# Passage from attention to feed-forward: last group's norm tile by tile, context sum from ScalarE's passes, folded factors

**Profile.** How to read it: one execution, slowest core, us unless ns; L and a number is a source line. 1 busy time by engine, 2 the same in 40 slices (tenths; PEclk the granted TensorE clock), 3 DMA queues, 4 the chain that set the end, 5 groups by cost and what they waited for, 6 DMA issues and landing times.

```text
span 364.8 us, 5628 instructions
## 1 busy us (share of the span) xinstructions
PE 340.1 (93%) x1985; PEld 240.8 (66%) x1985; DVE 282.3 (77%) x628; ACT 227.4 (62%) x321; POOL 63.5 (17%) x105
## 2 busy tenths in 40 slices
PE   0899899999999789988989999999999999999996
PEld 0667586788777223473567777777777779876555
DVE  3758968768875456588999999899989998638763
ACT  1244344254341656666799888888888889556462
POOL 3380101001001000071122200422242223001000
PEclk9989999999999999999999999999999999999999
DMA  5600000011100152200000000000000000000102
GB/s 172 169 3 2 0 3 1 2 29 31 29 0 2 29 116 65 51 1 0 0 2 3 0 0 0 0 0 2 0 0 0 0 0 2 0 3 0 31 29 57
DMA packets 12020, 7.58 MB, mean 21 GB/s; under 512 B 4440, under 2 KB 10336, under 8 KB 12000
## 3 DMA queue, kind: packets, MB, share of 16 engines
q1 hardware_dynamic: 11280, 7.25, 7.8%
q10 hardware_dynamic: 720, 0.07, 0.1%
HBM read 3.12 MB, written 1.05 MB: 11 GB/s over the span
## 4 chain that ended last, share of the span: by engine, by line
PE 84%; ACT 7%; DVE 6%; DMA 1%; issue 1%; POOL 0%; ACTq 0%
PE b L1548 15%; PE sc L1528 13%; PE b L1333 8%; PE turn L1539 7%; PE sc L1308 7%; PE sc L1588 3%; PE sc L1374 3%; PE turn L1605 2%; PE b L1605 2%; PE turn L1320 2%; PE turn L1281 2%; PE b L1320 2%; PE turn L1381 2%; PE turn L1386 1%; PE b L1588 1%; ACT probs L707 1%
## 5 line engine op out<-in xcount | busy, mean ns | idle before, releaser
L1548 PE MATMUL b<-v,pT 128*128 128x128 f32 x512 | 62.5, 275 | 0.0
L1548 PEld LDWEIGHTS b<-v,pT 128*128 128x128 f32 x512 | 59.8, 192 | 0.6 <-issue 0.5
L1073 DVE TENSOR_SCALAR band<-scores 128x2048 uint8<-128x2048 f32 (+1 forms) x51 | 56.9, 1170 | 0.9 <-ACT scores L668 0.9
L1528 PE MATMUL sc<-ybuf,qbuf 128*128 128x512 f32 x120 | 54.0, 593 | 0.0
L668 ACT ACTIVATE scores<-sc 128x1024 f32<-128x1024 f32 x32 | 32.7, 1027 | 17.4 <-PE sc L1528 14.5
L1333 PE MATMUL b<-v,pT 128*128 128x128 f32 x272 | 36.3, 280 | 1.9 <-DVE pT L921 1.9
L718 ACT ACTIVATE pT<-turn 128x1024 f32<-128x1024 f32 x32 | 32.8, 1025 | 6.0 <-PE turn L1539 6.0
L1333 PEld LDWEIGHTS b<-v,pT 128*128 128x128 f32 x272 | 32.8, 192 | 5.5 <-DVE pT L921 3.1
L1528 PEld LDWEIGHTS sc<-ybuf,qbuf 128*128 128x128 f32 x120 | 21.8, 191 | 22.0 <-issue 22.0
L1539 PEld LDWEIGHTS turn<-ident,probs 128*128 128x128 f32 x256 | 29.4, 141 | 9.8 <-issue 7.9
L1539 PE MATMUL turn<-ident,probs 128*128 128x128 f32 x256 | 33.3, 273 | 1.4 <-ACT pT L718 1.2
(11 more groups left out here) (271 smaller groups left out, 580.0 us busy)
## 6 DMA issues: line engine op xcount, KB each, us to landing
qT<-ybuf SPq DMA_DIRECT2D x24, 128.0 KB, 2.3
xres<-in_L_attn_x SPq DMA_DIRECT2D x4, 256.0 KB, 7.8
out<-xres SPq DMA_DIRECT2D x4, 256.0 KB, 2.3
wmod<-in_L_wmod SPq DMA_DIRECT2D x2, 192.0 KB, 5.7
wmod<-in_L_wmod SPq DMA_DIRECT2D x1, 384.0 KB, 7.8
wfc_raw<-in_L_ffn_w_fc SPq DMA_DIRECT2D x4, 64.0 KB
wpr_raw<-in_L_ffn_w_proj SPq DMA_DIRECT2D x1, 256.0 KB
wqkv<-in_L_attn_W_qkv SPq DMA_DIRECT2D x1, 192.0 KB, 4.2
```

The lines of the kernel that those rows point to most:

```text
L1073: last = nc.vector.tensor_scalar(steps8[:, k, a:b], scores[:, u, a:b], BAND_EDGES[k] / SCALE1, float(BAND_FLIPS[k]), ALU.is_ge, ALU.mult)
L1528: last = mm(bank[c], qbuf[:, u, :], kT[:, c * C:(c + 1) * C], start=True, stop=True)
L1548: last = mm(bank[6 + u][:, 0:P], pT[:, k // TPC, k % TPC, :], v[:, k, :], start=(k == 0), stop=(k == T - 1))
```

**Starting point.**

| What | us |
|---|---|
| median of 3 executions | 365.98 (365.88 to 371.7) |
| profiled execution, its own time | 367.07 |
| its span | 364.8 |
| TensorE busy | 340.1 (93%) |
| VectorE busy | 282.3 (77%) |
| ScalarE busy | 227.4 (62%) |
| GpSimd busy | 63.5 (17%) |

**Task.**

```python
h = layernorm(x) * (1 + ca) + sa
x = x + ga * causal_attention(h)          # 16 tiles of 128 rows
h = layernorm(x) * (1 + cb) + sb          # y, the feed-forward's input
gf = global_net(h.mean(axis=1))           # three small layers on one row: gelu, gelu, sigmoid
out = h
for _ in range(3):                        # three cycles
    tf = coupling_net(out)                # four layers on all rows
    combined = 0.7 * gf + 0.3 * tf
    coupling = 0.1 + adaptive_range * (combined - 0.5) * 2.0
    out = out + coupling * twist(out)
x = x + gb * out
# then layer 1: layernorm, attention with W_qkv and W_proj, eight experts
```

**Change tried.** The last group's statistics are taken after each tile. The norm, the transposes and ScalarE's pass of its first three tiles are placed within the work on the last tile, and one tile is left for after it. The turning of layer 1's expert weights and their copies move from behind the last tile's third chunk to ahead of its first. The sums for the mean are left by ScalarE's passes over y (`accum_out`), VectorE's five reductions and the scaling go, and `context_layer(0)` adds five columns in PSUM. The factors of `cpl_a` are folded beforehand, three operations become one. The order of the first cycle's layers is another on TensorE and ScalarE. The two products for layer 1's value weights (`wvp`) and VectorE's three operations on them move into the second cycle. Waits are renumbered; cut here.

```diff
-            for g in range(G):
+            for g in range(G - 1):
                 ln_rstd(1, g)
+            s = slice(LAST0 - 3, LAST0)
+            pool.wait_ge(early_stats, 1)
+            pool.tensor_scalar(veps[:, s], mv[:, s, 1], LN_EPS, None, ALU.add).then_inc(early_chain, 1)
+            pool.wait_ge(early_chain, 1)
+            pool.tensor_tensor(rstd[:, s], veps[:, s], neghalf[:, 0:TPC - 1], ALU.pow).then_inc(early_rstd, 1)
+            ln_rstd(1, G - 1, slice(LAST0, LAST0 + 1))
...
+                    n = j - QKV_JOBS
+                    if n == G - 1:
+                        ins = affine(yT, n, src, 0, 3, 4, C - P, C, ctx_parts[:, G:G + 1])
+                    else:
+                        ins = affine(yT, n, src, 0, 3, 4, total=ctx_parts[:, n:n + 1])
...
+            act.wait_ge(early_turned, 1)
+            affine(yT, G - 1, side_bank(T + 3), 0, 3, 4, 0, C - P, ctx_parts[:, G - 1:G])
             gelu1(1, 0, 0)
             gelu1(1, 1, 0)
+            gelu1(0, 0, 0)
             gelu2(1, 0)
-            gelu1(0, 0, 0)
+            fetch_side(T + 3)
+            act.wait_ge(gc_psum, 1)
+            nc.scalar.activation(g_a1[:, :], bank[CONTEXT_BANK][0:H2, 0:1], ACT.Gelu, bias=gb1s[:, :], scale=1.0 / S)\
+              .then_inc(gc_ready, 1)
             gelu3(1, 0)
-            fetch_side(T + 3)
-            tanh_z(1, 0)
-            gelu1(0, 1, 0)
-            act.wait_ge(gc_psum, 1)
-            nc.scalar.activation(g_a1[:, :], bank[CONTEXT_BANK][0:H2, 0:1], ACT.Gelu, bias=gb1s[:, :])\
-              .then_inc(gc_ready, 1)
             act.wait_ge(gc_psum, 2)
             nc.scalar.activation(g_a2[:, :], bank[CONTEXT_BANK][0:H3, 0:1], ACT.Gelu, bias=gb2s[:, :])\
               .then_inc(gc_ready, 1)
+            gelu1(0, 1, 0)
             act.wait_ge(gc_psum, 3)
             nc.scalar.activation(g_th[:, :], bank[CONTEXT_BANK][:, 0:1], ACT.Tanh, bias=gb3h[:, :], scale=0.5)\
               .then_inc(gc_ready, 1)
+            tanh_z(1, 0)
...
+            def tile_stats(i):
+                dve.wait_ge(attn_added, i + 1)
+                link(nc.vector.bn_stats(st[:, T + i, :], xres[:, i, :]))
+                return nc.vector.bn_aggr(mv[:, T + i, :], st[:, T + i, :])
+
+            def tile_norm(i):
+                return nc.vector.tensor_scalar(nrm[:, G - 1, i % TPC, :], xres[:, i, :],
+                                               mv[:, T + i, 0:1], rstd[:, T + i:T + i + 1], ALU.subtract, ALU.mult)
...
+                nc.vector.tensor_scalar(cpl_scale[:, :], arange[:, :], step_inv[:, :], 0.7, ALU.mult, ALU.mult)
+                nc.vector.tensor_scalar(cpl_base[:, :], step_inv[:, :], 0.1, None, ALU.mult)
...
+                if i == T - 1:
+                    dve.wait_ge(w1T_psum, 1)
+                    nc.vector.tensor_copy(wvT1[:, :], bank[2][:, 0:P])
+                    nc.vector.tensor_copy(wrT[:, :], bank[2][:, P:P + EXPERTS]).then_inc(wv1T_ready, 1)
+                    later_weights()
+                    dve.wait_ge(early_rstd, 1)
+                    nrm_free(G - 1)
+                    for t in range(T - TPC, T - 1):
+                        last = tile_norm(t)
+                    last.then_inc(early_norm, 1)
...
-                if i == T - 3:
-                    context_part(0)
-                    context_part(1)
-                if i == T - 2:
-                    context_part(2)
-                if i == T - 1:
-                    dve.wait_ge(w1T_psum, 1)
-                    nc.vector.tensor_copy(wvT1[:, :], bank[2][:, 0:P])
-                    nc.vector.tensor_copy(wrT[:, :], bank[2][:, P:P + EXPERTS]).then_inc(wv1T_ready, 1)
...
-                if i % TPC == TPC - 1:
+                if i >= T - TPC:
+                    last = tile_stats(i)
+                    if i == T - 2:
+                        last.then_inc(early_stats, 1)
+                    if i == T - 1:
+                        last.then_inc(stats_ready, 1)
...
-            later_weights()
-            ln_norm(2 * G - 1, G - 1)
-            dve.wait_ge(wvp_psum, 1)
-            nc.vector.tensor_tensor(wvp1[:, :], bank[WVP_BANK][:, 0:P], gate_row[:, 1, :], ALU.mult)
-            link(nc.vector.tensor_tensor(add1_pre[:, :], bank[WVP_BANK][:, P:2 * P], bproj_row[:, :], ALU.add))
-            nc.vector.tensor_tensor(add1_row[:, :], add1_pre[:, :], gate_row[:, 1, :], ALU.mult)\
-              .then_inc(wvp_ready, 1)
-            context_part(G - 1)
-            for r in range(2):
-                dve.wait_ge(y_ready[r], 2)
-            link(nc.vector.reduce_sum(ctx_sum[:, :], ctx_parts[:, :], AX.X))
-            nc.vector.tensor_scalar(ctx_mean[:, :], ctx_sum[:, :], 1.0 / S, None, ALU.mult).then_inc(ctx_ready, 1)
-
-
-
+            dve.wait_ge(rstd_ready, 2 * G)
+            tile_norm(T - 1).then_inc(norm_ready, 1)
             dve.wait_ge(gc_ready, 3)
-            link(nc.vector.tensor_scalar(cpl_a0[:, :], g_th[:, :], 0.7, None, ALU.mult))
-            link(nc.vector.tensor_scalar(cpl_a1[:, :], cpl_a0[:, :], arange[:, :], None, ALU.mult))
-            nc.vector.tensor_scalar(cpl_a[:, :], cpl_a1[:, :], 0.1, step_inv[:, :], ALU.add, ALU.mult)\
+            nc.vector.tensor_scalar(cpl_a[:, :], g_th[:, :], cpl_scale[:, :], cpl_base[:, :], ALU.mult, ALU.add)\
...
+                        if (r, u, cyc) == (0, 0, 1):
+                            dve.wait_ge(wvp_psum, 1)
+                            nc.vector.tensor_tensor(wvp1[:, :], bank[WVP_BANK][:, 0:P], gate_row[:, 1, :], ALU.mult)
+                            link(nc.vector.tensor_tensor(add1_pre[:, :], bank[WVP_BANK][:, P:2 * P], bproj_row[:, :], ALU.add))
+                            nc.vector.tensor_tensor(add1_row[:, :], add1_pre[:, :], gate_row[:, 1, :], ALU.mult)\
+                              .then_inc(wvp_ready, 1)
...
+                if j == T + 3:
+                    pe.wait_ge(norm_ready, 2 * G)
+                    last = tr(dst[:, C - P:C], nrm[:, G - 1, TPC - 1, :], ident[:, :])
+                elif j >= QKV_JOBS:
...
+            def early_turn():
+                pe.wait_ge(early_norm, 1)
+                pe.wait_ge(side_ready, QKV_JOBS + G - 1)
+                for t in range(TPC - 1):
+                    last = tr(side_bank(T + 3)[:, t * P:(t + 1) * P], nrm[:, G - 1, t, :], ident[:, :])
+                last.then_inc(early_turned, 1)
...
                 pe.wait_ge(ld_moe, 96)
+                pe.wait_ge(exp_done, first_chunk(T))
...
-                    if i == T - 1 and c == n - 1:
+                    if i == T - 1 and c == 0:
                         later_weights()
+                    if i == T - 1 and c == n - 2:
+                        early_turn()
...
-                pe.wait_ge(*((ctx_ready, 1) if k == 0 else (gc_ready, k)))
-                w, a, m = ((g1s, ctx_mean, H2), (g2s, g_a1, H3), (g3b, g_a2, P))[k]
-                mm(bank[CONTEXT_BANK][0:m, 0:1], w[:, :], a[:, :], start=True, stop=True).then_inc(gc_psum, 1)
+                if k == 0:
+                    pe.wait_ge(attn_added, T)
+                    for n in range(G + 1):
+                        last = mm(bank[CONTEXT_BANK][0:H2, 0:1], g1s[:, :], ctx_parts[:, n:n + 1],
+                                  start=(n == 0), stop=(n == G))
+                else:
+                    pe.wait_ge(gc_ready, k)
+                    w, a, m = ((g2s, g_a1, H3), (g3b, g_a2, P))[k - 1]
+                    last = mm(bank[CONTEXT_BANK][0:m, 0:1], w[:, :], a[:, :], start=True, stop=True)
+                last.then_inc(gc_psum, 1)
...
             pe.wait_ge(wv1T_ready, 1)
+            pe.wait_ge(wmoe_ready, 1)
             layer1(1, 0, 0)
             layer1(1, 1, 0)
-            mm(bank[WVP_BANK][:, 0:P], wvT1[:, :], wproj1[:, :], start=True, stop=True)
-            mm(bank[WVP_BANK][:, P:2 * P], bv1_b[:, :], wproj1[:, :], start=True, stop=True).then_inc(wvp_psum, 1)
+            layer1(0, 0, 0)
             layer2(1, 0)
-            pe.wait_ge(wmoe_ready, 1)
-            layer1(0, 0, 0)
+            side_job(T + 3)
             layer3(1, 0)
-            side_job(T + 3)
+            pe.wait_ge(side_ready, QKV_JOBS + G)
+            context_layer(0)
+            layer1(0, 1, 0)
+            context_layer(1)
             layer4(1, 0)
-            pe.wait_ge(side_ready, QKV_JOBS + G)
-            layer1(0, 1, 0)
-            for k in range(3):
-                context_layer(k)
-            pe.wait_ge(wvp_ready, 1)
+            context_layer(2)
             layer2(0, 0)
...
-                stay_warm(0, 1)
+                if cyc == 1:
+                    mm(bank[WVP_BANK][:, 0:P], wvT1[:, :], wproj1[:, :], start=True, stop=True)
+                    mm(bank[WVP_BANK][:, P:2 * P], bv1_b[:, :], wproj1[:, :], start=True, stop=True)\
+                      .then_inc(wvp_psum, 1)
                 for r, u in ((1, 0), (1, 1), (0, 0)):
                     layer1(r, u, cyc + 1)
                 layer2(1, cyc + 1)
+                pe.wait_ge(wvp_ready, 1)
                 layer1(0, 1, cyc + 1)
```

(72 more changed lines are left out.)

**Outcome.** The kernel now needs 1.0% less time.

| What | before, us | after, us |
|---|---|---|
| median of 18 executions of each (lowest to highest) | 368.1 (365.37 to 371.7) | 364.22 (363.37 to 365.5) |
| profiled execution, its own time | 367.07 | 363.88 |
| its span | 364.8 | 361.8 |
| its TensorE busy | 340.1 (93%) | 337.2 (93%) |
| its VectorE busy | 282.3 (77%) | 279.6 (77%) |

The ratio is 0.9897 (95% interval 0.9873 to 0.9921): the kernel after is 1.0% faster, some 3.8 us, where 0.5 us was forecast. The median of before rose from 365.98 to 368.1 us between 3 executions and 18. Single executions of one kernel differ in the granted TensorE clock, so each comparison that follows says at which clock it was made, and executions more than 1.5% above the fastest of their kernel are left out of the ratios.

A forecast was written before the change was run, and what follows sets the result against it. The prediction took one chain through the passage, mostly on TensorE, up to the second row's second layer getting through ScalarE, as the bound: 365.98 - 0.75 (passage, net) + 0.3 (second cycle) = 365.5 us, range 364.4 to 366.7.

The forecast's parts named there:

- the passage: From the last tile's addition to the second row's second ScalarE pass: 0.75 us gained, net of 0.5 us lost before it.
- the end of the attention: Last tile: weight turning fills TensorE's 0.75 us wait, but the last addition starts near 115.3 instead of 114.82: 0.5 us lost.
- VectorE's queue at the last tile: Weight copies, three normalizations and one tile's statistics ahead of the last two chunk copies: 6.3 us, ending near 113.8, not 112.33.
- ScalarE's second pass of the second row: In the first cycle, starts the repeating cycle: put at 125.9 us instead of 126.64, waiting for two tanh passes moved ahead.
- the right stations: Passage times: last y columns at 120.3, context's first layer 121 to 121.8, coupling factor 124.9, second row's second ScalarE pass 125.9.
- The second cycle: Two products replace one filler there, about 0.3 us more on TensorE, with nothing to absorb it: 0.3 us lost.
- 0.04 us of issue: Second cycle: the next first layer started within 0.04 us of its state being ready, so nothing absorbs the added products.

**Why the prediction was wrong.**

The change made the kernel 1.0% faster (ratio 0.9897, 0.9873 to 0.9921), some 3.8 us; 0.5 us was forecast, 365.5 us in a range of 364.4 to 366.7, from one sum along TensorE's work, and the measured 364.22 us lies below it. The main cause is the new order of the first cycle's layers on TensorE and ScalarE. With that order alone put back and all else of the change kept, the ratio to the kernel before was 0.9977 (0.9929 to 1.0025), no gain that can be measured. The order acts in two ways of about equal size: through the clock, some 2.0 us on average, by itself; and through a shorter passage, some 1.9 us, together with other parts of the change.

1. **The clock, which the prediction put at nothing.** It has no term for it: the one profiled execution of the kernel before had a granted clock of 1.00 from 60 to 150 us, and the sum starts from 365.98 us, the median of three executions. By their times, two of those three (365.88 and 365.98 us) were executions that kept the clock in the passage, which is chance (those that lost it took some 368 us or more); the median of 18 was 368.1 us, and these 2.1 us are most of the miss in the gain. In 21 of 29 later executions of the same kernel the mean clock was 0.991 or less and the span 365.8 us or more, against 363.2 us at a clock of 1.00. A profiled one of 367.7 us shows the clock at 0.50 (1.2 GHz) from about 125.3 to 132 us, in the passage itself, behind four microseconds in which TensorE was busy 2.7 us; the stretch from the last tile's first turning to the second cycle's first layer of chunk 2 took 28.26 us there and 25.45 us at full clock. That is 2.8 us in about seven executions of ten, 2.0 us on average, an estimate from this trace and those counts; of the 18 executions of the kernel after none had a mean clock below 0.995. That TensorE's pauses have a part in it was shown by filling them in the kernel before with products that nobody reads: the mean clock of 12 executions was 0.993 or more, and the median fell from 368.16 to 366.44 us although the work had grown. The new order alone in the kernel before had the same effect (366.29 us, none of 12 below 0.994).

   The Trainium skill, "TensorE: Matmul & The Clock Gate", section "What's actually happening", says that throttled is the default state and activity releases it, with the two levels of 1.2 and 2.4 GHz. The rows agree: the clock stood at 0.50 inside the fall and at 1.00 outside it, and TensorE was busy throughout 129 to 132 us, before it rose again. The same section calls the number of slow products at a kernel's start variable from run to run. Here a fall in mid-kernel varies too: another profiled execution of before, with TensorE as little busy ahead of 125 us (1.51 and 1.14 us of the two microseconds to 123 and the two to 125, against 1.45 and 1.21), kept its clock.

2. **The passage at equal clock: the mechanism was right, its size too small.** The prediction had 0.75 us gained there, net of 0.5 us lost at the end of the attention. At full clock the stretch above went from 25.45 to 23.07 us, 2.4 us gained, and the whole kernel from 363.2 to 361.4 us of span, 1.8 us. Two terms were mis-sized, and a third was left out.
   - VectorE's queue at the last tile, longer by the moved copies and norms, was put at 6.3 us, which is about the sum of the durations. Its operations of 0.68 us start 0.59 us apart, so it took 5.5 us, and TensorE's work, not the queue, set the end. Instead of 0.5 us lost, 0.16 us were gained (7.26 to 7.10 us from the last tile's first turning to the feed-forward's first layer).
   - From the last tile's addition to ScalarE's second pass of the second row it was to be 10.6 us (115.3 to 125.9); it was 9.6 (113.84 to 123.42), and 11.8 before (114.82 to 126.64). The prediction had the right stations but each too late: counted from that addition, the end of the context's first layer at 6.5 us instead of 5.9 (it took 0.53 us with its ten small products, where 0.8 was allowed), and the coupling factor at 9.6 instead of 8.6.
   - The folding of the coupling factor beforehand had no cost in the prediction. Its two operations stand on VectorE's chain near 36 us and make it 0.31 us longer (0.16 to 0.47 us from `step_inv` to `step_signed`), and that delay is still there at the last tile. What the folding saves, from three operations at 125.91 to 126.56 us to one of 0.27 us, is on the passage's chain in neither kernel. So the passage's 2.4 us, less this and the 0.13 us of point 4, are some 1.9 us, next to the 1.8 us between the spans.

3. **What makes the passage shorter.** Not one part. With the old order and the rest of the change the one execution at full clock had a span of 363.3 us, as long as before; with the new order alone in the kernel before it was 363.0 to 363.4 us, as long too. The order shortens the passage only with other parts of the change; the trace with the new order alone points to the weight copies ahead of the last tile's end and the sums off VectorE, since without them the chain waits for the two copies (to 116.42 us) and for the sums (120.03 to 121.11 us). The split norm, which looks like the heart of the change, was worth 0.4 us when it alone was undone (23.51 us for the stretch), and the products moved out of the passage 0.44 us there, less 0.16 us given back in the second cycle. How much the early weight copies and the sums are worth each was not tried.

4. **The second cycle: 0.3 us lost was forecast.** It lost 0.13 us, a pause of TensorE ahead of the third cycle's last first layer (143.34 to 143.47 us). VectorE's three operations on the products stand ahead of the state that this layer needs, from 141.06 to 141.87 us, so that state ended only at 143.32 us; with the products and these operations back in the first cycle the pause is gone, and the rest of the kernel took 0.16 us less. The two products themselves cost nothing: from the second cycle's first layer of chunk 2 to the third cycle's second layer it took 12.62 us before (132.91 to 145.53) and 12.62 after (129.71 to 142.33). The prediction read 0.04 us of issue as the whole slack; TensorE had stood idle 0.21 us there for its state, and three first layers back to back take 2.83 us.

**What to carry to other kernels.**

Where a chain passes through many short layers, look at several executions and at the granted clock of each before a median is taken for the time of a chain: a stretch with pauses on TensorE can run at either level from one execution to the next, and an order that places them otherwise, or even products that nobody reads, can be worth as much as a shorter chain. Undo the order of issue as an experiment of its own; parts that look like the substance of a change may only make room for it. Work that is moved out of a chain costs again where the engine that it moves to is the chain. Add up a queue by the distance from start to start, not by durations.

**What the runs showed that was not expected.**

In the kernel before, the clock fell to 0.50 for about 7 us although no pause of TensorE from 119 to 125.3 us was longer than 0.71 us. Nor do pauses always bring a fall: in the kernel before with only the new order of layers TensorE was busy 0.45 of the microsecond from 120 to 121 and 0.05 of that from 125 to 126 in the profiled execution, which kept its clock, and the mean clocks of all 12 executions show no such fall. Which property of the pauses decides was not tried.
